# A graph layer's edge loop: the small first matmul of two quads in two 32-row tiles of TensorE, its input reloaded by halves

## What was changed

A quad's lengths now take 32 rows instead of 16, so four quads fill the 128 rows, and a turn has two halves. fc1 of a quad is a matmul over its 32 rows only, with weights of 32 rows (one copy for each of the four places; the weight tensor shrinks from 512 to 64 KB). In every second step TensorE issues fc1 of two quads in a row, in neighbouring 32-row tiles, into two PSUM banks. SBUF holds the lengths of one turn; SP reloads each half (256 KB) in the loop once its four fc1 are done, 26 reloads in all, and the loads of three times 1 MB before the loop are gone.

```diff
-BASIS_ROWS = 16
+BASIS_ROWS = 32
+GROUP = 4
...
-        fc1_sb = sb("fc1_sb", [P, BODY, P])
-        len_sb = sb("len_sb", [P, (TURNS + 1) * QE])
+        fc1_sb = sb("fc1_sb", [P, P])
+        len_sb = sb("len_sb", [P, 2, QE])
...
-            def load_lengths(i):
-                cols = slice(LEN_CUTS[i] * QE, (LEN_CUTS + (TURNS + 1,))[i + 1] * QE)
-                sp.dma_start(len_sb[:, cols], lengths[:, cols]).then_inc(s_len if i else s_len_first, 16)
+            def load_lengths(half, turn):
+                cols = bass.ds((turn * 2 + half) * QE, QE)
+                sp.dma_start(len_sb[:, half, :], lengths[:, cols]).then_inc(s_len[half], 16)
...
-            load_lengths(0)
+            for half in range(2):
+                load_lengths(half, 0)
...
-            for i in range(1, len(LEN_CUTS)):
-                load_lengths(i)
...
                     turn = r * TURNS + b
+                    for half in range(2):
+                        sp.wait_ge(fc1_done, turn * BODY + GROUP * (half + 1))
+                        load_lengths(half, b + 1)
...
-            def fc1(col, group, i):
-                nc.tensor.matmul(fc1_ps[i][:, :], fc1_sb[:, group, :], len_sb[:, col],
+            def fc1(quad, i):
+                half, rows = quad // GROUP, slice(quad % GROUP * BASIS_ROWS, (quad % GROUP + 1) * BASIS_ROWS)
+                nc.tensor.matmul(fc1_ps[i][:, :], fc1_sb[rows, :], len_sb[rows, half, :],
                                  start=True, stop=True).then_inc(fc1_done, 1)
...
-            pe.wait_ge(s_len, 16 * (len(LEN_CUTS) - 1))
...
                         fc2((j + 1) % 2)
-                        fc1(bass.ds((b + (j + 2) // BODY) * QE, QE), (j + 2) % BODY, i)
+                        if j % 2 == 0:
+                            quad = (j + 2) % BODY
+                            if quad % GROUP == 0:
+                                pe.wait_ge(s_len[quad // GROUP], (r * TURNS + b + (j + 2) // BODY) * 16 + 16)
+                            for k in range(2):
+                                fc1(quad + k, k)
```

More of the change, by code:

```diff
@@ L61 @@
 LN_EPS = 1e-5
-LEN_CUTS = (0, 2, 6, 10)
 STD_AT = 3
@@ L69 @@
 ROUND_UP = 0.51
-assert BODY * BASIS_ROWS == P
+assert GROUP * BASIS_ROWS == P and BODY == 2 * GROUP and BASIS <= BASIS_ROWS
 assert QUADS % BODY == 0 and SLOTS == BODY and EARLY < AHEAD < SLOTS
@@ L200, in edge_conv_program @@
         s_ea = sem("s_ea")
-        s_len_first = sem("s_len_first")
-        s_len = sem("s_len")
+        s_len = [sem(f"s_len{h}") for h in range(2)]
         s_src = sem("s_src")
@@ L307, in _ @@
             sp.dma_start(dst_sb[:, :], dst_tiles).then_inc(s_dst, 16)
-            sp.dma_start(fc1_sb[:, :, :], fc1_w).then_inc(s_fc, 16)
-            load_lengths(0)
+            sp.dma_start(fc1_sb[:, :], fc1_w).then_inc(s_fc, 16)
+            for half in range(2):
+                load_lengths(half, 0)
             sp.dma_start(src_sb[:, :], src_rows[:, 0:P]).then_inc(s_src, 16)
@@ L843, in _ @@
             pe.wait_ge(s_fc, 16)
-            pe.wait_ge(s_len_first, 16)
+            pe.wait_ge(s_len[0], 16)
             pe.wait_ge(s_ht, ng)
-            fc1(slice(0, QE), 0, 0)
+            fc1(0, 0)
             for g in range(2, 5):
                 self_maps(g)
-            fc1(slice(0, QE), 1, 1)
+            fc1(1, 1)
             pe.wait_ge(s_early, 2)
@@ L967 @@
             consts[:, C_DUE + turn * BODY + at:C_DUE + QUADS] = max(0, (turn * 2 + k + 1 - LEAD) * P)
-    fc1_w = np.zeros((BODY, BASIS_ROWS, BODY, P), f)
-    for j in range(BODY):
-        fc1_w[j, :BASIS, j, :HID] = L0_gnn_W_fc1
+    fc1_w = np.zeros((GROUP, BASIS_ROWS, P), f)
+    fc1_w[:, :BASIS, :HID] = L0_gnn_W_fc1
     def tiles(a, extra):
@@ L980 @@
     dst_p = np.concatenate([dst, np.repeat(dst[-1:], E - EDGES)])
-    len_p = np.zeros((BODY, BASIS_ROWS, TURNS, QE), f)
-    len_p[:, :BASIS] = padded(lens, E).reshape(TURNS, BODY, QE, BASIS).transpose(1, 3, 0, 2)
-    len_p = len_p.reshape(P, TURNS * QE)
+    len_p = np.zeros((GROUP, BASIS_ROWS, TURNS, 2, QE), f)
+    len_p[:, :BASIS] = padded(lens, E).reshape(TURNS, 2, GROUP, QE, BASIS).transpose(2, 4, 0, 1, 3)
+    len_p = len_p.reshape(P, TURNS * 2 * QE)
     arrays = {
@@ L987 @@
         "consts": consts,
-        "fc1_w": fc1_w.reshape(P, BODY, P),
+        "fc1_w": fc1_w.reshape(P, P),
         "src_idx": tiles(src_p, AHEAD * TQ),
@@ L993 @@
         "edge_at": tiles(padded(ea, E), TQ),
-        "lengths": np.concatenate([len_p, len_p[:, :QE]], axis=1),
+        "lengths": np.concatenate([len_p, len_p[:, :2 * QE]], axis=1),
     }
```

## What the kernel has to compute

```python
h = relu(layernorm(x))
y = tensor_product(h, node_attr, W_l1)                # per node, 128 features
a = silu(edge_len[E, 10] @ W_fc1[10, 100] / sqrt(10)) # per edge
w = a @ W_fc2[100, 128] / sqrt(100)
msg = products(w, y[src], edge_attr[E, 4])            # w1*y0*e0, w4*(y1.e1), w2*y0*e1, w3*y1*e0
agg = segment_sum(msg, dst) / 4
out = x + sin(pi/8) * tensor_product(h, node_attr, W_sc) + cos(pi/8) * tensor_product(agg, node_attr, W_l2)
```

## Baseline

| | |
|---|---|
| time, median of 3 | 530.39 us |
| profiled execution | 529.94 us, span 528.1 us |
| PE busy | 506.6 us (96%) |
| POOL busy | 387.0 us (73%) |
| DVE / ACT busy | 364.1 us (69%) / 261.5 us (50%) |
| gathers of the loop (POOL) | 387, min 940, median 944, mean 947, max 1114 ns |
| idle of POOL before them | 123.2 us, 111.9 us of it "issue" |
| fc1 in the loop (PE) | 208 instructions, 107.4 us, 598 ns each |
| chain that ended last | PE 65%, POOL 20%, issue 8%, others 7% |
| PE clock | 1.00 of full speed in the whole loop |
| PE busy, 60 to 360 us / 410 to 510 us | 100% / 95% |
| DMA, mean | 74 GB/s |

### Profiler output for the unedited kernel

The page is one execution under the profiler, slowest core; times in us unless marked ns, Lnnn a source line. Parts: engine busy times, 40 slices in busy tenths (PEclk is TensorE's granted clock), DMA queues, the critical chain, the costliest instruction groups (busy, mean ns, idle before and its releaser), DMA issues.

```text
span 528.1 us, 12910 instructions
## 1 busy us (share of the span) xinstructions
PE 506.6 (96%) x3791; PEld 447.6 (85%) x3791; DVE 364.1 (69%) x1043; ACT 261.5 (50%) x708; POOL 387.0 (73%) x411
## 2 busy tenths in 40 slices
PE   7886999999999999999999999999999999999996
PEld 6875888888888888888899898898888887887885
DVE  6885767677777677776776767767666666666764
ACT  6875526446355265363553653644535426526522
POOL 7774777777777777777777777777777777777770
PEclk8997999999999999999999999999999999999999
DMA  9981222221221222222212222122222122222221
GB/s 255 258 344 32 56 67 55 55 65 50 60 62 52 58 61 59 60 55 55 65 50 60 61 53 69 50 59 60 55 55 65 50 60 60 54 58 61 53 56 30
DMA packets 26846, 38.82 MB, mean 74 GB/s; under 512 B 7229, under 2 KB 19389, under 8 KB 26453
## 3 DMA queue, kind: packets, MB, share of 16 engines
q0 software_dynamic: 12896, 26.44, 19.2%
q1 hardware_dynamic: 13941, 12.27, 7.3%
HBM read 35.21 MB, written 3.47 MB: 73 GB/s over the span
## 4 chain that ended last, share of the span: by engine, by line
PE 65%; POOL 20%; issue 8%; DVE 2%; DMA 2%; ACT 1%; DVEq 1%; POOLq 0%; ACTq 0%; SPq 0%
POOL y_src L366 18%; PE agg_ps L904 14%; PE w_ps L834 13%; PE fc_ps L829 12%; PE agg_ps L900 12%; PE win_ps L878 10%; POOL y_src L352 3%; PE flush_ps L868 2%; PE flush_ps L863 1%; DMA y_src<-x_dram,idx_sb 1%; DMA idx_sb<-src_idx_dram 1%; DMA y_src<-y_table,idx_now 0%; DVE prod L732 0%; ACT agg L285 0%; ACT y_src L433 0%
## 5 line engine op out<-in xcount | busy, mean ns | idle before, releaser
L366 POOL DMA_INDIRECT y_src<-y_table,idx_now x387 | 366.5, 947 | 123.2 <-issue 111.9
L439 ACT ACTIVATE h_sb<-fc_ps 128x512 f32<-128x512 f32 x105 | 62.7, 597 | 211.2 <-PE fc_ps L829 210.8
L615 DVE SCALAR_TENSOR_TENSOR sel<-agg_ps,dst_rel,ea_sb 128x168 f32<-128x168 f32 x416 | 134.4, 385 | 3.8
L900 PEld LDWEIGHTS agg_ps<-sel,prod 128*128 128x128 f32 x832 | 102.6, 192 | 22.5 <-issue 22.3
L834 PE MATMUL w_ps<-c_sb,h_sb 128*128 128x128 f32 x840 | 113.5, 278 | 5.1 <-ACT h_sb L439 5.1
L904 PE MATMUL agg_ps<-sel,prod 128*128 128x126 f32 x832 | 118.1, 285 | 0.0
L878 PEld LDWEIGHTS win_ps<-xn,hot 128*128 128x128 f32 x650 | 85.7, 193 | 37.8 <-issue 37.8
L457 ACT ACTIVATE hot<-src_sb,c_sb 128x128 f32<-128x128 int32 x330 | 105.0, 390 | 18.2 <-PE win_ps L878 15.8
L900 PE MATMUL agg_ps<-sel,prod 128*128 128x42 f32 x832 | 103.5, 275 | 6.4 <-DVE prod L732 6.2
L829 PE MATMUL fc_ps<-len_sb,fc_sb 128*128 (+1 forms) x212 | 109.5, 598 | 0.0
L834 PEld LDWEIGHTS w_ps<-c_sb,h_sb 128*128 128x128 f32 x840 | 103.1, 193 | 5.7 <-ACT h_sb L439 5.2
(11 more groups left out here) (97 smaller groups left out, 211.8 us busy)
## 6 DMA issues: line engine op xcount, KB each, us to landing
y_src<-y_table,idx_now POOLq DMA_INDIRECT x387
len_sb<-lengths_dram SPq DMA_DIRECT2D x3, 1024.0 KB
out_dram<-out_sb SPq DMA_DIRECT2D x14, 128.0 KB, 1.9
y_table<-xn SPq DMA_DIRECT2D x6, 256.0 KB, 3.3
src_sb<-src_rows_dram SPq DMA_DIRECT2D x14, 64.0 KB
ea_sb<-edge_at_dram SPq DMA_DIRECT2D x1, 840.0 KB, 6.8
out_sb<-x_dram SPq DMA_DIRECT2D x1, 832.0 KB, 7.7
out_sb<-x_dram SPq DMA_DIRECT2D x1, 512.0 KB, 4.6
```

The costliest lines, as they stand in the source:

```text
L366: pool.indirect_dma_start(y_src[:, slot, t, 0:FEAT], None, y_table[:, :], bass.IndirectOffsetOnAxis(idx_now[:, slot, t:t + 1], 0),).then_i ...
L439: nc.scalar.activation(h_sb[:, i, :], fc1_ps[i][:, :], ACT.Silu, scale=C_FC1).then_inc(silu_done, 1)
L615: last = nc.vector.scalar_tensor_tensor(sel[:, i, t, :, :], places.unsqueeze(1).to_broadcast([P, NK, WIN]), dst_rel[:, bass.ds(col + t, 1) ...
L900: nc.tensor.matmul(agg_ps[i][:, 0:WIN], prod[:, i, t, 0, :], sel[:, i, t, 0, :], start=(t == 0), stop=(t == TQ - 1))
```

## A guess before measuring

GpSimd's gathers were taken to bound the kernel, so only the setup and the gathers' pace could move the end: 530.4 − 1.0 (setup) − 0.5 (early waits) + 0.5 (reloads) = 529.4 us, 8 in 10 between 527.6 and 531.6.

## Measured

The kernel now needs 0.68% more time.

The changed kernel took 534.03 us (median of 8 runs, 533.4 to 537.96) against 530.57 us for the kernel before in the same session: a ratio of 1.0068, 95% interval 1.0049 to 1.0087. It is slower by about 3.5 us. The profiled execution took 534.21 us, with a span of 532.1 us against 528.1.

A forecast was written before the change was run, and what follows sets the result against it.

The forecast's parts named there:

- the bound: Edge loop: GpSimd's gathers, 38.9 us per turn against TensorE's 35.67, set the end; TensorE's saving is not on that path.
- The saving itself: TensorE in the edge loop: if two 32-row tiles run at once, about 0.43 us less per quad, some 45 us over 104.
- the early waits: Small early waits for staged indices: taken as 0.5 us off the total time.
- the setup: Before the loop: without three 1 MB length loads and 448 KB of weights, the gather at 45.72 us starts 1 us earlier.
- the reloads: Inside the loop: 26 transfers of 256 KB beside the gathers may add up to 1 us; 0.5 us in the sum.
- the case on the other side: Reloads stretch two gathers each, 52 x 0.1 us, giving 530.4 + 5 − 1.5 = 534 us; chance of slower overall 0.16.
- The feared fall: TensorE's clock falls once it idles some 0.8 us per quad in the loop; called dearer than the 534 us case, unsized.

## Looking back

### Why the prediction was wrong

**Main cause.** The fc1 matmuls on 32-row tiles lengthen the stretch at the loop's start in which TensorE is granted half its clock. It was 13.7 us in the changed kernel, against 6.8 us before. With fc1 alone put back to 128 rows, and the pairs, the half-turn buffers and the reloads kept, the stretch was 6.8 us again and the kernel took 530.59 us against 530.53. During the stretch TensorE is late, VectorE, which waits for its sums (6.35 us up to 55.42 us, where it had waited 3.82), frees the gather buffers late, ScalarE stages the indices late, and GpSimd, whose 387 gathers pace everything behind, waits 1.32, 0.98 and 2.88 us where it had waited 1.02 and 0.61. That is 3.25 of the 4.0 us by which the profiled span grew (532.1 against 528.1), and the last gather shows it still, starting at 518.69 us instead of 514.81. A smaller part, 0.47 us, comes from the setup.

**Right: the bound.** The prediction said that GpSimd's gathers, at 38.9 us a turn against TensorE's 35.67, set the end, and that TensorE's saving would buy nothing. None of it reached the end. The saving itself was half of what was expected, 0.43 us per quad or some 45 us. fc1 of two quads fell from 2 x 0.86 to 1.06 us, but the matmuls right behind a pair take 0.20 us longer (1.09 against 0.89), so 0.46 us are saved per pair, 0.23 per quad, about 24 us over 104 quads. The Trainium skill, page "TensorEngine Tiling (Array Packing)", section "Key Properties", says that a change of the tiling mode drains TensorE. The trace fits that, with 1.26 us for a pair and the return to full rows, though no run here measured a drain alone.

**The step that failed: the early waits.** The sum took 0.5 us off for the small waits for staged indices, and gave no reason of its own for it. They grew by 3.25 us instead. The prediction also said that the gathers wait for TensorE only once, 4.50 us at 45.72 us; the kernel before has two more waits in the loop, 1.02 us at 50.19 and 0.61 us at 55.48 us, at the end of its low stretch and behind it. The prediction looked for a fall of the clock only late in the loop, where TensorE idles 0.8 us per quad, and took the clock before to be 1.00 in the whole loop. It was 0.50 from 43.0 to 49.9 us: TensorE idles 5.06 us before the loop, and both kernels start it at the low clock. That this would last twice as long with 32-row tiles stood in no term of the sum. The Trainium skill, page "TensorE: Matmul & The Clock Gate", section "What's actually happening", calls the low clock the default, which activity releases. The trace agrees in that it fell in an idle stretch or at its end; but in the changed kernel TensorE's windows were busy in full from 46 to 58 us and the clock stayed at 0.50.

**Also off: the setup.** A gain of 1.0 us was expected at the gather after the twelfth, from 3 MB fewer bytes of lengths in the setup. It started at 46.19 us instead of 45.72, 0.47 us later. The missing bytes brought little: VectorE's step that had waited for the last early gather began at 27.04 us instead of 27.18, and TensorE's behind it at 31.06 instead of 31.29. Then TensorE lost more than that on two single fc1 in 32-row tiles. One takes 1.05 us until the next matmul (36.97 to 38.02 us; before 36.80 to 37.66, 0.86 us), and the groups on both sides of it take about 0.1 us more each (0.99 against 0.89). TensorE ended the setup 0.47 us later than before, and ScalarE's first one-hot, TensorE's loop and the gather followed by the same time. With fc1 on 128 rows and all else as in the changed kernel, TensorE again began at 31.06 us and that gather started at 45.49 us, so the 32-row matmuls cost 0.70 us here. The first gather of all waited for the table's store until 28.18 us instead of 26.44, but the kernel before, with matmuls of ones added in TensorE's idle stretch ahead of the loop, waited until 26.80 us with them in one place and 28.85 us in another, so that is not the change, and a wait further on hid it.

**Also off: the reloads.** They were given 0.5 us, and in the case on the other side, at 534 us, they were to stretch the gathers by 5 us. That the time came out at 534.03 us is luck, for the mechanism was another: the gathers' mean was 947 ns with the 26 reloads, as before, and without the reloads the kernel took 535.4 us.

**The late clock.** The feared fall came: after gaps of up to 1.9 us the clock was 0.50 in stretches near 291 to 305, 370 to 373, 407 to 421 and 486 to 489 us. In this execution it cost nothing that the profile shows, since no gather waited behind 64.18 us and the time from the last gather to the end stayed 13.4 us. In others it did: where a low stretch of 3.4 us fell behind the last gather, from 521 or 523 us on, the time from that gather to the end was 14.2 to 14.3 us instead of 13.3. That was so in one profiled execution each of the changed kernel with such added matmuls in either place, and of the one with fc1 on 128 rows in pairs. Without the reloads it was 14.8 us, with the clock low from 490 to 503 us, ahead of the last gather; what made it so long was not followed up.

**What stays open.** With 14 matmuls of ones added in TensorE's idle stretch before the loop the clock was 1.00 through its start and all three waits were gone; the changed kernel then took 532.07 us, a ratio of 1.0021 (0.9989 to 1.0053), and the kernel before with the same matmuls 530.18 us, 0.9993. With 22 of them further ahead the two took 532.55 and 530.95 us. So 1.6 to 1.9 us between the kernels are left by the medians when the stretch at the loop's start is gone, though the intervals overlap in both cases. The traces show two candidates, the 0.70 us of the setup and about 1 us at the end where a low stretch falls there; how often it falls there is not known, as each kernel has one trace, and no run takes either away alone. Nor do the runs say whether it is the fewer rows or the two tiles at once that hold the clock low: a 32-row fc1 issued singly in every step was not tried.

### What to carry to other kernels

When an engine that is not the bottleneck is relieved, ask what it delays in its worst stretch, not on average: here TensorE held back GpSimd, which paces the loop, for only 20 us at the loop's start, and those 3.25 us were never given back. A row of 40 slices hides such a stretch. When matmuls are packed into tiles, count the matmuls on both sides of them too: a pair at 1.06 us cost 1.26. An idle stretch of TensorE before a loop is followed by a start at half the clock, and matmuls on a part of the rows may prolong it even though the profile shows TensorE busy; compare the granted clock in small windows. Filling the idle with matmuls only helps where nothing that others wait for stands behind them in TensorE's order: 22 of them before the semaphore increment that starts ScalarE's first one-hot moved the loop's first gather from 46.19 to 48.90 us, while 14 behind it moved it to 46.98 us.

### What was not expected of the hardware

- At the loop's start, with TensorE's windows busy in full, the granted clock came back after 6.8 us with fc1 on 128 rows (two kernels) and after 13.7 and 13.6 us with fc1 on 32-row tiles (two kernels), one execution each. Where the clock fell at 32 to 33 us, in the setup, the low stretch was 3.4 us with fc1 on 128 rows (the kernel before with 14 extra matmuls) and 10.2 us with 32 rows (the kernel without reloads).
- In the gather-bound stretch the kernel before kept the clock at 1.00 until 520 us with TensorE 95% busy; the changed one had low stretches from 291 us on, of 13.7, 3.4, 13.7 and 3.4 us. So the low stretch is not always the longer one with 32-row tiles. The kernel with 128 rows in the same pairs had two of 3.4 us, at 442 and 521 us.
- A pair of fc1 matmuls in two 32-row tiles took 1.06 us until the next matmul and a single one 1.05 us, so the second ran beside the first; one over 128 rows took 0.86 us.
- 26 DMAs of 256 KB beside 387 gathers left their mean at 947 ns.
